# Gather ids as the first transfer, table 0's ids spread by a matmul, and weight loads and dense products in other places

## What was changed

SyncE's first DMA is `ids` (the gathers' ids). It then loads table 0's ids as one row of one partition, and the two halves of table 0, which ScalarE's queue issued before. The row is converted by VectorE and spread over 128 partitions by one matmul into PSUM; table 0's `select` k = 0 to 3 read it from there, the rest still read `ids_rep`. The arithmetic that numbers the last chunk's rows (`number_last`, 8 small VectorE operations) moves from before the first `select` to behind table 3's. `w1p` and `w2` wait for other gathers of chunk 2, and `b2` and `w3` are loaded behind chunk 0's stores. The dense part of `layer1(0)` (8 matmuls) stands between turnings of chunk 2 in two halves. The last chunk's bias is added by VectorE and not by a matmul.

```diff
-    LOW_BEFORE = [[4, 6], [4]] + [[4]] * (NS - 2)
+    LOW_BEFORE = [[4, 6], [2]] + [[4]] * (NS - 2)
-    COPY_BEFORE = [6] + [5] * NS
+    COPY_BEFORE = [4] + [5] * NS
-    WARM_UP = 11
+    WARM_UP, SPREAD_AFTER = 9, 6
+    SPREAD_READ = 4
...
+        ids_spread = gram[BANKS - 1][:, 0:B]
...
         def _(sp):
+            sp.dma_start(ids[:, :], ids_gather).then_inc(ids_in, 16)
+            sp.dma_start(ids_row[:, :], ids_select[0:1, :]).then_inc(ids_row_in, 16)
+            for ks in parts(0):
+                come = first_part_in if ks.stop < KS else table_in[0]
+                sp.dma_start(table[:, 0, ks, :], table_rows[0, :, ks, :]).then_inc(come, 16)
...
-                if i == 0:
-                    sp.dma_start(ids[:, :], ids_gather).then_inc(ids_in, 16)
-                else:
+                if i > 0:
...
             for j in range(BLOCKS):
-                sp.wait_ge(gathered[0][2 * j], 32)
+                sp.wait_ge(gathered[0][j], 32)
                 sp.dma_start(w1p[:, j, :], w1_pairs[:, j, :]).then_inc(w1p_in, 16)
             for half in range(2):
-                sp.wait_ge(gathered[0][2 * BLOCKS + 2 * half], 32)
+                sp.wait_ge(gathered[0][BLOCKS + 1 + half], 32)
...
-            sp.dma_start(b2_rep[:, :], b2_row.broadcast_to([P, H2])).then_inc(finish_in, 16)
-            sp.dma_start(w3_rep[:, :], w3_row.broadcast_to([P, H2])).then_inc(finish_in, 16)
...
             for strip in range(STRIPS):
                 store_strip(sp, 0, strip).then_inc(pairs_out[0], 16)
+            sp.dma_start(b2_rep[:, :], b2_row.broadcast_to([P, H2])).then_inc(finish_in, 16)
+            sp.dma_start(w3_rep[:, :], w3_row.broadcast_to([P, H2])).then_inc(finish_in, 16)
...
-            for ks in parts(0):
-                come = first_part_in if ks.stop < KS else table_in[0]
-                act.dma_start(table[:, 0, ks, :], table_rows[0, :, ks, :]).then_inc(come, 16)
...
-                dve.wait_ge(ids_rep_in[i % RAW], 16 * (i // RAW + 1))
+                if i > 0:
+                    dve.wait_ge(ids_rep_in[i % RAW], 16 * (i // RAW + 1))
...
-                    nc.vector.tensor_scalar(select[i % 2][:, k, :], ids_rep[:, i % RAW, :], row_id[:, k:k + 1],
+                    if i == 0 and k == 0:
+                        dve.wait_ge(ids_spread_done, 1)
+                    if i == 0 and k == SPREAD_READ:
+                        dve.wait_ge(ids_rep_in[0], 16)
+                    source = ids_spread if i == 0 and k < SPREAD_READ else ids_rep[:, i % RAW, :]
+                    nc.vector.tensor_scalar(select[i % 2][:, k, :], source, row_id[:, k:k + 1],
                                             None, ALU.is_equal).then_inc(select_done, 1)
...
-                if c < LAST:
-                    nc.vector.tensor_tensor(h2[:, :], layer2_place,
-                                            b2_rep[:, :], ALU.add).then_inc(h2_done, 1)
-                    dve.wait_ge(h2_done, c + 1)
+                nc.vector.tensor_tensor(h2[:, :], layer2_place,
+                                        b2_rep[:, :], ALU.add).then_inc(h2_done, 1)
+                dve.wait_ge(h2_done, c + 1)
...
-            number_last()
+            dve.wait_ge(ids_row_in, 16)
+            nc.vector.tensor_copy(ids_row_r[:, :], ids_row[:, :]).then_inc(ids_row_done, 1)
             for i in range(NS):
                 make_select(i)
                 if i == 3:
+                    number_last()
                     index_last()
...
             place_group(index_of[2, 0])
+            dve.wait_ge(w1d_in, 32)
+            nc.vector.tensor_tensor(w1d_sum[:, :], w1d[:, 0, :], w1d[:, 1, :], ALU.add).then_inc(w1_summed, 1)
             keep(0)
...
             place_group(index_of[2, 4])
-            dve.wait_ge(w1d_in, 32)
-            nc.vector.tensor_tensor(w1d_sum[:, :], w1d[:, 0, :], w1d[:, 1, :], ALU.add).then_inc(w1_summed, 1)
...
-            for _ in range(WARM_UP):
+            for n in range(WARM_UP):
+                if n == SPREAD_AFTER:
+                    pe.wait_ge(ones_r_done, 1)
+                    pe.wait_ge(ids_row_done, 1)
+                    nc.tensor.matmul(ids_spread, ones_r[:, :], ids_row_r[:, :],
+                                     start=True, stop=True).then_inc(ids_spread_done, 1)
...
             turn(index_of[2, 3])
+            layer1(0, [0], tile_order(0)[:M1 // 2])
             turn(index_of[2, 4])
+            layer1(0, [0], tile_order(0)[M1 // 2:])
             grams(2)
-            layer1(0, range(BLOCKS + 1))
+            layer1(0, range(1, BLOCKS + 1))
...
             layer2(2)
-            bias2()
             layer1(LAST, range(1, BLOCKS + 1))
             layer2(LAST)
```

More of the change, by code:

```diff
@@ L133, in build_tower @@
         ids_rep = sb("ids_rep", [P, RAW, B], int32)
+        ids_row = sb("ids_row", [1, B], int32)
+        ids_row_r = sb("ids_row_r", [1, B], fp32r)
+        ones = sb("ones", [1, P])
+        ones_r = sb("ones_r", [1, P], fp32r)
         row_int = sb("row_int", [P, KS], int32)
@@ L149, in build_tower @@
         ident = sb("ident", [P, P])
-        ones = sb("ones", [1, P])
         ident_r = sb("ident_r", [P, P], fp32r)
@@ L177, in build_tower @@
         ids_own_in = sem("ids_own_in")
+        ids_row_in = sem("ids_row_in")
+        ids_row_done = sem("ids_row_done")
+        ones_done = sem("ones_done")
+        ones_r_done = sem("ones_r_done")
+        ids_spread_done = sem("ids_spread_done")
         places_done = sem("places_done")
@@ L194, in build_tower @@
         zeros_done = sem("zeros_done")
-        ones_done = sem("ones_done")
         w1_summed = sem("w1_summed")
@@ L605, in finish @@
                 dve.wait_ge(layer2_done, c + 1)
-                if c < LAST:
-                    nc.vector.tensor_tensor(h2[:, :], layer2_place,
-                                            b2_rep[:, :], ALU.add).then_inc(h2_done, 1)
-                    dve.wait_ge(h2_done, c + 1)
-                nc.vector.scalar_tensor_tensor(out=weighed[:, :], in0=h2[:, :] if c < LAST else layer2_place, scalar=0.0, in1=w3_rep[:, :],
+                nc.vector.tensor_tensor(h2[:, :], layer2_place,
+                                        b2_rep[:, :], ALU.add).then_inc(h2_done, 1)
+                dve.wait_ge(h2_done, c + 1)
+                nc.vector.scalar_tensor_tensor(out=weighed[:, :], in0=h2[:, :], scalar=0.0, in1=w3_rep[:, :],
                                                op0=ALU.max, op1=ALU.mult,
@@ L615, in _ @@
             nc.vector.memset(ones[:, :], 1.0).then_inc(ones_done, 1)
+            dve.wait_ge(ones_done, 1)
+            nc.vector.tensor_copy(ones_r[:, :], ones[:, :]).then_inc(ones_r_done, 1)
             dve.wait_ge(ident_done, 2)
@@ L731, in gram_strip, with layer1 @@
                 op.then_inc(strip_done, 1)
-            def layer1(c, blocks):
+            def layer1(c, blocks, tiles=None):
                 for k in blocks:
@@ L740, in layer1 @@
                             pe.wait_ge(w1_summed, 1)
-                            pe.wait_ge(w1p_in, 16 * BLOCKS)
-                            pe.wait_ge(w2_in, 32)
                         elif c == LAST:
@@ L754, in layer1 @@
                         else:
+                            if c == 0:
+                                pe.wait_ge(w1p_in, 16 * BLOCKS)
                             pe.wait_ge(pairs_in[c][k - 1], 16)
@@ L757, in layer1 @@
                         weights, moving = w1p[0:rows_in, k - 1, :], pair_rows[0:rows_in, c % LAST, k - 1, :]
-                    for m in tile_order(c):
+                    for m in tiles or tile_order(c):
                         clears = k == 0 and (m < 2 or c == CHUNKS - 1)
@@ L763, in layer1 @@
                             op.then_inc(layer1_done, 1)
[L765 to L769, removed]
             def layer2(c):
                 if c == 0:
+                    pe.wait_ge(w2_in, 32)
                     pe.wait_ge(kept_dve, 2 * LAST)
@@ L781, in layer2 @@
                     op = nc.tensor.matmul(layer2_place, h1[:, k, :], w2[:, k, :],
-                                          start=(i == 0 and c < LAST), stop=(i == M1 - 1))
+                                          start=(i == 0), stop=(i == M1 - 1))
                     if i == M1 - 1:
```

## What the kernel has to compute

```python
e = jnp.stack([tbl_0[ids[:, 0]], ..., tbl_25[ids[:, 25]]], axis=1)            # [512, 26, 128]
combined = jnp.concatenate([dense[:, None, :], e], axis=1)                     # [512, 27, 128]
interactions = jnp.einsum('bfd,bgd->bfg', combined, combined)[:, IU0, IU1]     # 351 pairs
z = jnp.concatenate([dense, interactions, dense], axis=1)                      # [512, 607]
h = jnp.maximum(z @ W_top1 + b_top1, 0.0)                                      # [512, 512]
h = jnp.maximum(h @ W_top2 + b_top2, 0.0)                                      # [512, 256]
y = h @ W_top3                                                                 # [512, 1]
```

## Where the time went without the edit

| What | Value |
|---|---|
| Median of 3 runs (lowest, highest) | 110.55 us (110.21, 111.02) |
| The profiled execution: own time, span | 111.28 us, 109.5 us |
| TensorE busy, matmuls | 99.4 us (91%) x1071 |
| VectorE busy | 62.8 us (57%) |
| GpSimd busy | 64.2 us (59%) |
| Chain that ended last: PE, DMA, DVE, POOL | 72%, 10%, 5%, 5% |
| Granted clock of TensorE 61.30 to 66.00 us | 0.70 of full; 1.00 from 67 us on |

### Its profile

How to read it: one execution, slowest core, us unless ns; L and a number is a source line. 1 busy time by engine, 2 the same in 40 slices (tenths; PEclk the granted TensorE clock), 3 DMA queues, 4 the chain that set the end, 5 groups by cost and what they waited for, 6 DMA issues and landing times.

```text
span 109.5 us, 2816 instructions
## 1 busy us (share of the span) xinstructions
PE 99.4 (91%) x1071; PEld 80.7 (74%) x1071; DVE 62.8 (57%) x142; ACT 53.6 (49%) x83; POOL 64.2 (59%) x69
## 2 busy tenths in 40 slices
PE   5979799999999999999995897959999999998990
PEld 2338587888888688888882795849898998996870
DVE  4399899798898887979804024342234246412121
ACT  3088758697979979779724230311220142411020
POOL 3067788787777777777777777777777500020000
PEclk9999999999999999999999579999999999999999
DMA  2896897957678586726446486949729612221000
GB/s 55 271 402 229 218 270 286 212 219 243 162 275 222 198 287 159 239 56 234 139 128 171 138 190 127 174 100 174 163 72 201 140 51 53 79 63 29 0 0 1
DMA packets 20595, 17.59 MB, mean 161 GB/s; under 512 B 14197, under 2 KB 15553, under 8 KB 20583
## 3 DMA queue, kind: packets, MB, share of 16 engines
q1 hardware_dynamic: 10633, 11.62, 36.5%
q0 software_dynamic: 1952, 3.95, 13.8%
q10 hardware_dynamic: 7997, 1.85, 8.2%
HBM read 15.71 MB, written 1.70 MB: 159 GB/s over the span
## 4 chain that ended last, share of the span: by engine, by line
PE 72%; DMA 10%; DVE 5%; POOL 5%; issue 3%; ACT 1%; ACTq 0%; DVEq 0%
PE gram L681 30%; PE mlp L760 10%; PE gram L715 7%; PE gram L781 6%; PE turned L695 6%; POOL rows L390 5%; PE mlp L662 5%; DMA table<-in_table_rows 5%; DMA rows<-in_every_table,ids 5%; PE gram L729 4%; PE gram L760 3%; DVE select L534 2%; DVE table_lo L540 2%; PE turned L760 1%; PE gram L769 1%
## 5 line engine op out<-in xcount | busy, mean ns | idle before, releaser
L390 POOL DMA_INDIRECT rows<-in_every_table,ids x45 | 48.3, 1074 | 17.8 <-issue 13.1
L681 PE MATMUL gram<-select,table_hi 128*128 128x512 f32 x88 | 34.5, 401 | 0.0
L681 PE MATMUL gram<-select,table_lo 128*128 128x512 f32 x88 | 33.8, 394 | 0.6 <-DVE table_lo L540 0.6
L534 DVE TENSOR_SCALAR select<-ids_rep,row_id 128x512 fp32r<-128x512 int32 x77 | 32.3, 488 | 1.6 <-DMA ids_rep<-in_ids_select 1.6
L681 PEld LDWEIGHTS gram<-select,table_lo 128*128 128x128 f32 x88 | 16.5, 188 | 4.4 <-DVE table_lo L540 1.0
L681 PEld LDWEIGHTS gram<-select,table_hi 128*128 128x128 f32 x88 | 16.5, 188 | 3.4
L441 ACT COPY feats<-gram 128x512 f32<-128x512 f32 (+1 forms) x12 | 13.5, 1145 | 9.8 <-PE gram L681 9.8
L396 POOL DMA_INDIRECT rows<-in_every_table,ids_every x15 | 14.3, 956 | 4.6 <-issue 4.6
L540 DVE TENSOR_TENSOR table_lo<-table,mlp 128x1024 fp32r<-128x1024 f32 (+1 forms) x12 | 13.6, 1132 | 4.9 <-PE mlp L662 4.8
L415 ACT CAST table_hi<-table 128x1024 fp32r<-128x1024 f32 (+1 forms) x12 | 12.3, 1023 | 3.4 <-DMA table<-in_table_rows 3.4
L695 PE MATMUL turned<-ident,rows 128*128 128x128 f32 x60 | 10.8, 284 | 3.3 <-DMA rows<-in_every_table,ids 2.3
(11 more groups left out here) (60 smaller groups left out, 73.9 us busy)
## 6 DMA issues: line engine op xcount, KB each, us to landing
table<-in_table_rows SPq DMA_DIRECT2D x10, 512.0 KB, 6.0
ids_rep<-in_ids_select SPq DMA_DIRECT2D x11, 256.0 KB, 4.4
pairs_scratch<-products ACTq DMA_DIRECT2D x8, 108.0 KB
w1p<-in_w_pairs SPq DMA_DIRECT2D x3, 252.0 KB
rows<-in_every_table,ids POOLq DMA_INDIRECT x45, 3.8
table<-in_table_rows ACTq DMA_DIRECT2D x2, 256.0 KB, 5.0
w1d<-in_w_dense SPq DMA_DIRECT2D x2, 256.0 KB, 3.3
w<-in_w SPq DMA_DIRECT2D x2, 256.0 KB
```

Source lines behind the costliest of these rows:

```text
L390: pool.indirect_dma_start(rows[:, c % 2, n, :], None, every_table, bass.IndirectOffsetOnAxis(ids[:, col:col + 1], 0), element_offset=first ...
L534: nc.vector.tensor_scalar(select[i % 2][:, k, :], ids_rep[:, i % RAW, :], row_id[:, k:k + 1], None, ALU.is_equal).then_inc(select_done, 1)
L681: op = nc.tensor.matmul(looked_up_place(i), part[i % 2][:, k, :], select[i % 2][:, k, :], start=(part is table_hi and k == ks[0] == 0), st ...
```

## On the chip

Change in run time: +2.4%.

The changed kernel takes 113.75 us (median of 4 runs, 112.11 to 114.68) against 110.57 us before (110.21 to 111.02). The medians are 3.2 us apart. The ratio is 1.0236 with a 95% interval of [1.012, 1.0352], so the kernel is slower. The profiled execution took 113.76 us, with a span of 111.7 us. Throughout, ratios and their intervals leave out the runs that took over 1.5% longer than the fastest of the same kernel.

A forecast was written before the change was run, and what follows sets the result against it. The prediction took the chain of gathers, not TensorE, to bound the kernel where the change acts; savings of 2.8, 1.0 and 0.8 us sum to 4.6, less 0.9, for a likeliest 106.7 us, range 105.2 to 108.8.

The forecast's parts named there:

- I take off 0.9 us for weights that now compete with the gathers and for chunk 0's pair loads, which have less time: Gathers and chunk 0's pair loads: 0.9 us deducted from the gain for competing weights and less time for those loads.
- The strongest way to the other side: Around `grams(1)`: TensorE idles, clock falls, weights slow gathers, look-ups held over 3 us; 112 us; chance of slower 0.05.
- The gathers' chain bounds the kernel, and the ids land early: Gathers through chunk 2's turning: ids as first DMA land near 3.2 us, making every gather about 2.8 us earlier.
- The dense products fill waits: Between chunk 2's turning and layer 1's pair part: dense products move into TensorE's waits or ScalarE's copies, saving 1.0 us.
- The end saves 0.8 us: Kernel end: bias wait and matmul go, 0.59 + 0.69 us; VectorE gains one 0.42 us addition; 0.8 us saved.
- The start matters little and vanishes in TensorE's waits: First look-ups: later table 0 and row numbering at table 3 vanish in TensorE's 2.3 us of waits for gathers.

## Review

### Why the prediction was wrong

The prediction was 106.7 us, in a range of 105.2 to 108.8, with 86% for faster by over 1%; the kernel became slower, 113.75 us for 110.57.

**The main cause is the place of the two 128 KB broadcasts of b2 and w3.** The change issues them on SyncE's queue behind chunk 0's stores, at 70.5 us, 3 us ahead of the loads that bring chunk 0's pair products back. Moved in the same way in the kernel before, with nothing else changed, they cost 3.65% by themselves (115.76 us against 111.31). With only them put back, the changed kernel took 110.01 us for 113.75 (four runs from 108.73 to 113.21 us).

How they do it is less simple than a late load. In the changed kernel three things come late while they move: TensorE's last matmuls of `grams(2)` (3.3 us of standing still for 0.8 with the broadcasts elsewhere), ScalarE's stores of chunk 1 (their issue holds ScalarE 7.0 us for 4.4) and the pair loads (6.4 us from issue to landing for 4.3). The standing still is the larger part of the wait: the last matmuls end at 78.65 us, and the pair loads hold TensorE for another 1.3 us only. With the broadcasts moved in the kernel before, TensorE stood still for 4.75 us and never waited for the pair loads. In both cases the granted clock falls behind the pause (0.50 from 80 to 84 us in the second). In the changed kernel TensorE is all but idle from 74.8 to 80 us, its granted clock is 0.62 from 80 to 84.5 us, on the way between the low level of 1.2 GHz and the full one of 2.4, and 24 matmuls that otherwise take 2.9 us take 4.5.

The failing step, as it was put: "I take off 0.9 us for weights that now compete with the gathers and for chunk 0's pair loads, which have less time." Loads in competition were seen, but not which ones: the sum never asked what the moved broadcasts would stand in front of, and 0.9 us was set against about 4 us that they cost (4.1 us by the ratio when moved alone, 3.7 us by the medians when put back). The strongest way to the other side that the prediction named ended at 112 us, with a fallen clock and look-ups held by more than 3 us; both came. But it had weights that slow the gathers as the reason, and the first gather kept its lead of 3.4 us while two broadcasts held up what came after.

The other steps:

- *The gathers' chain bounds the kernel, and the ids land early: 2.8 us.* Right in kind, smaller in size. With the ids first as the only change, the kernel before becomes 1.7% faster [0.5, 2.8] (109.32 us for 110.48), less than 2 us. The ids' landing was put near 3.2 us; in the changed kernel the first gather starts at 2.68 us, a lead of 3.4 us.
- *The dense products fill waits: 1.0 us.* Right in its order: in the kernel with the start and the broadcasts put back, all eight run before `grams(2)`, and the pair part follows that at once. No run had this move alone, so its size is not shown.
- *The end saves 0.8 us.* Right, slightly low: from chunk 2's layer 2 to the last VectorE operation it is 8.26 us before and 7.24 after, 1.0 us.
- *The start matters little and vanishes in TensorE's waits.* Wrong. The start is what the change does to the first look-ups: table 0 and its ids on SyncE's queue, the ids spread by a matmul, the copies of table 1 and the row numbering in other places. The look-ups end 4.2 us late (61.7 for 57.5 us), where TensorE had 2.3 us of waits for gathered rows to lose it in. Table 1 is issued 1.2 us later and lands at 10.4 us, its copy now stands earlier in TensorE's order, and the wait of 2.23 us costs clock as well (0.57 from 11.5 to 15.5 us). It is not the main cause: with only the start put back the kernel still took 112.18 us, 1.5% over before. With the broadcasts back as well, putting the start back gave another 1.0 us between two profiled executions, and 2.6 us by the medians.

With the start and the broadcasts both put back, the rest of the change gives 3.0% (108.16 us for 111.31), 3.2 us where the prediction had 3.9 (its own sum, 4.6 less 0.9 us, is 3.7). So most of the gain was there, and the broadcasts and, after them, the start used it up. The new waits of `w1p` and `w2` are in this rest and were not tried alone.

The Trainium skill has a rule that bears on this, "DMA: Bandwidth & Descriptors", section "Queues, rings and completion order": each DMA engine goes round the queues that have work for it, and takes one queue's descriptors in ring order. The trace of the changed kernel agrees in part: ScalarE's stores crawled at 97 to 156 packets in a microsecond while the broadcasts moved (73 to 76 us), and went at 944 and 1,001 in the two microseconds behind them. With the broadcasts moved in the kernel before it does not look like taking turns: ScalarE's queue moved no packet from 72 to 75 us, though the issue of its stores had begun at 70.48 us and only 34% of the engines' time was taken. With only the start of the changed kernel put back it was the same: the issue of the stores began at 68.27 us, and ScalarE's queue moved 2 packets from 70 to 73 us, at 25% of the engines' time. So engines that are all taken don't explain the jam. What in the broadcasts held up the other queues stays open: issuing them behind the pair loads, or from another queue, was not tried.

### What to carry to other kernels

A load that is needed late is not free wherever it fits: look at what else is on its way at the moment when it moves, above all a store and reload that TensorE will wait for. The two small broadcasts here cost nothing that shows in a stretch in which nobody waited for a DMA, and about 4 us in the other. And where several waits are parallel, taking the first away (here the gathers') shows the next one close behind, so measure its slack before booking the gain.

### What the runs showed of the hardware

- A broadcast of a 1 KB row to 128 partitions is slow for its bytes, and its price varies: about 183 ns of engine time for each of the 170 packets of 0.16 MB from 73 to 76 us of the changed kernel, 91 ns for each of the 175 packets of 0.16 MB from 72 to 75 us of the kernel before with the broadcasts moved. With the broadcasts elsewhere, the same queue's 268 packets of 0.13 MB, the pair loads among them, took 11.3% of 16 engines in 4 us, 27 ns each.
- While such broadcasts were on their way, other queues could stand still on engines that were mostly idle: no packet of ScalarE's stores in 3 us at 34% of the engines' time (the kernel before with the broadcasts moved).
- TensorE can stand still with all its data there. In six traces one packet of the instruction queue is seen shortly before the last matmuls of chunk 2 go on: in the half microsecond from 75.5 us and matmuls at 78.14 (changed kernel), from 76.0 and 78.87 (kernel before, broadcasts moved), from 73.0 and 75.83 (changed kernel, start put back), from 72.0 and 75.03 (changed kernel, broadcasts put back), from 72.5 and 75.20 (changed kernel, both put back), from 74.5 and 76.96 (kernel before). The matmuls went on 2.5 to 3.0 us after the start of that half microsecond in all six. In the three traces in which it lay 2.0 to 2.3 us ahead of the last matmul before the pause, the wait was 0.15 to 0.83 us; in the three in which it lay 0.7, 1.3 and 1.9 us behind that matmul, the wait was 3.30, 4.13 and 4.75 us. The Trainium skill, "Runtime: NRT & Kernel Launch", section "Instruction fetch mechanics", says that each sequencer fetches its instructions in 16 KiB blocks through a DMA queue of its own, mostly hidden; the packet of 0.02 MB fits that, and here, behind the broadcasts, the wait was not hidden. That the matmuls waited for this packet is a reading of the order in time; no run isolated it.
- Issuing a DMA can itself hold an engine: one of ScalarE's stores took 4.7 us to issue in the changed kernel, and ScalarE computed nothing meanwhile.
